# Loading W_i in two parts, the first ahead of x's second half

**Trace summary.** One profiled execution on the slowest core, in us unless ns is written; L12 is line 12 of the kernel. 1 busy time (PEld: TensorE's weight loads), 2 busy tenths in 40 slices (PEclk: granted clock), 3 DMA queues, 4 the chain that ended last, 5 costly groups with the idle time before them and its releaser, 6 DMA issues.

```text
span 90.9 us, 1041 instructions; the slowest of 8 cores (80.4 to 90.9 us)
## 1 busy us (share of the span) xinstructions
PE 86.4 (95%) x347; PEld 68.6 (75%) x347; DVE 70.4 (77%) x101; ACT 62.5 (69%) x88; POOL 17.4 (19%) x52
## 2 busy tenths in 40 slices
PE   3999999999999999999999999999999999999970
PEld 3998983446888888888888888888888873688860
DVE  0398999959976954999997989994719999699060
ACT  6019699498859299798679999179489899850000
POOL 4007987850082000083000000000000000000000
PEclk9999998888888888888888888888888888888888
DMA  2924977287810150000000000000000000000524
GB/s 14 309 87 115 266 195 238 80 214 206 320 46 0 44 187 4 0 0 4 0 7 0 0 0 0 0 0 0 0 0 0 0 0 0 0 0 7 231 86 145
DMA packets 3141, 6.37 MB, mean 70 GB/s; under 512 B 448, under 2 KB 704, under 8 KB 3136
## 3 DMA queue, kind: packets, MB, share of 16 engines
q1 hardware_dynamic: 3136, 6.31, 24.4%
HBM read 5.26 MB, written 1.05 MB: 69 GB/s over the span
## 4 chain that ended last, share of the span: by engine, by line
PE 88%; DMA 4%; DVE 2%; ACT 1%; SPq 0%; issue 0%
PE psA L336 34%; PE psB L336 31%; PE psC L336 12%; PE psA L546 5%; PE psC L546 5%; DMA x_in<-x 4%; PE psC L378 1%; DVE stats L820 1%; DVE xn L840 1%; PE psB L369 0%; DVE acc L962 0%; ACT w_hi L631 0%; SPq L300 0%; ACT std L637 0%; ACT xt_hi L644 0%
## 5 line engine op out<-in xcount | busy, mean ns | idle before, releaser
L902 DVE SCALAR_TENSOR_TENSOR y<-psA,par,y 128x511 f32<-128x511 f32 (+2 forms) x18 | 12.5, 739 | 0.2
L738 ACT ACT_TABLE_LOAD x7 | 9.0, 1283 | 0.8 <-PEq L1189 0.7
L336 PE MATMUL psB<-y_hi,w_lo 128*128 128x512 f32 x18 | 7.8, 433 | 0.0
L336 PE MATMUL psB<-y_hi,w_hi 128*128 128x512 f32 x18 | 7.8, 433 | 0.0
L336 PE MATMUL psB<-ident 128*128 128x128 f32 x28 | 5.7, 385 | 1.5 <-POOL minus_half L1130 1.5
L336 PEld LDWEIGHTS psB<-ident 128*128 128x128 f32 x28 | 5.3, 291 | 1.5 <-POOL minus_half L1130 1.5
L336 PE MATMUL psA<-y_hi,w_hi 128*128 128x512 f32 x18 | 6.1, 433 | 0.0
L336 PE MATMUL psA<-y_hi,w_lo 128*128 128x512 f32 x18 | 6.1, 433 | 0.0
L336 PE MATMUL psB<-y_lo,w_hi 128*128 128x512 f32 x18 | 5.7, 433 | 0.0
L879 DVE SCALAR_TENSOR_TENSOR mixed<-mixed,par,xt 128x512 f32<-128x512 f32 x8 | 5.5, 746 | 0.1
L820 DVE BATCH_NORM_STATS2 stats<-x_in 128x6 f32<-128x256 f32 x8 | 3.0, 417 | 3.0 <-DMA x_in<-x 2.9
(11 more groups left out here) (162 smaller groups left out, 224.3 us busy)
## 6 DMA issues: line engine op xcount, KB each, us to landing
x_in<-x SPq DMA_DIRECT2D x4, 256.0 KB, 3.7
x_in<-x_t SPq DMA_DIRECT2D x2, 512.0 KB, 6.1
z<-weights SPq DMA_DIRECT2D x2, 384.0 KB, 4.6
w_full<-weights SPq DMA_DIRECT2D x3, 256.0 KB, 5.6
out_t<-acc SPq DMA_DIRECT2D x3, 256.0 KB, 2.4
a<-weights SPq DMA_DIRECT2D x1, 576.0 KB, 7.2
hb<-weights SPq DMA_DIRECT2D x1, 576.0 KB, 5.4
w_full<-weights SPq DMA_DIRECT2D x1, 384.0 KB, 7.8
```

Source lines behind the costliest of these rows:

```text
L336: return nc.tensor.matmul(dst, lhs, rhs, start=start, stop=stop)
L738: nc.scalar.activation(table_probe[:, 1 + n:2 + n], table_probe[:, 0:1], function)
L902: V.scalar_tensor_tensor(out=y[:, c, late:T], in0=u_psum[:, c, 0:T - late], scalar=pcol("conv_w", c * TAPS + n), in1=y[:, c, late:T], op0= ...
```

**Old kernel.**

| what | value |
|---|---|
| time, median of 3 runs | 93.22 us (93.11 to 93.48) |
| the profiled execution's own time | 93.11 us |
| its span on the slowest core, core 7 | 90.9 us |
| spans of cores 0 to 5 / cores 6 and 7 | 80.4 to 80.8 / 90.8 and 90.9 us |
| mean granted TensorE clock, cores 0 to 5 / 6 and 7 | 0.996 to 1.000 / 0.839 and 0.838 |
| busy: TensorE, VectorE, ScalarE, GpSimd | 95%, 77%, 69%, 19% of the span |
| chain that ended last: TensorE, DMA, VectorE, ScalarE | 88%, 4%, 2%, 1% |
| HBM traffic | 5.26 MB read, 1.05 MB written, 69 GB/s over the span |

**Reference program.**

```python
xn   = (x - mean(x)) / sqrt(var(x) + 1e-5)              # x: 1024 x 256
gate = xn @ Wg.T;  u = xn @ Wi.T                        # Wi, Wg: 384 x 256
y    = causal_conv4(u) + conv_b
ig   = sigmoid(y @ lru_Wi.T + lru_bi);  rg = sigmoid(y @ lru_Wg.T + lru_bg)
alpha = exp(-8 * softplus(lam) * rg);  beta = sqrt(1 - alpha**2 + 1e-6)
h_t  = alpha_t * h_{t-1} + beta_t * ig_t * y_t
hawk = (gelu(gate) * h) @ Wo.T
xr, xk = mixes of xn and of xn one token earlier, by mu_r and mu_k
rwkv = sigmoid(xr @ W_r.T) * (square(relu(xk @ W_k.T)) @ W_v.T)
out  = x + hawk + rwkv
```

**Modification.** W_i is loaded by two transfers of 192 KB, one for each half of the input channels, each with a semaphore of its own; the first is issued between the two halves of x, the second behind them. ScalarE takes the first transposed part of x and rounds the first part of W_i ahead of the root of x's second half, and the second parts behind it. The first load behind W_i, W_g, waits for both transfers.

```diff
-        w_loaded = {n: sem(f"w_loaded_{n}") for n in WCOL}
+        w_loaded = {n: sem(f"w_loaded_{n}") for n in WCOL if n != "Wi"}
+        wi_loaded = sems("wi_loaded", KD)
...
+            def load_input_weight(k):
+                sp_eng.dma_start(raw["Wi"][:, k * H:(k + 1) * H], stored("Wi")[:, k * H:(k + 1) * H]
+                                 ).then_inc(wi_loaded[k], 16)
+
...
             load_x(A, 0)
+            load_input_weight(0)
             load_x(A, 1)
-            load_weight("Wi")
+            load_input_weight(1)
             sp_eng.dma_start(par[:, :], params).then_inc(p_loaded, 16)
-            sp_eng.wait_ge(w_loaded["Wi"], 16)
+            for k in range(KD):
+                sp_eng.wait_ge(wi_loaded[k], 16)
             load_weight("Wg")
...
             def round_weight_part(name, k):
                 _, K, n = WCOL[name]
-                act.wait_ge(w_loaded[name], 16)
+                act.wait_ge(wi_loaded[k], 16)
...
             deviation(0)
+            take_xt_high(0, 0)
+            round_weight_part("Wi", 0)
             deviation(1)
-            for k in range(KD):
-                take_xt_high(0, k)
-                round_weight_part("Wi", k)
+            take_xt_high(0, 1)
+            round_weight_part("Wi", 1)
             take_xt(0, half_tokens[0])
```

**Outcome.** The edit saved 8.2% of the run time.

The changed kernel took 85.58 us (median of 4 executions, 84.93 to 86.13) beside 93.25 us of the kernel before (4 executions, 93.11 to 93.48): ratio 0.918, 95% interval 0.909 to 0.927. Later measurements on three chips show that this ratio compares executions under unequal clocks; the two that hold both kernels find the changed one 2.5 and 3.1% slower at the same level of the clock.

What follows compares the result with a forecast made beforehand. TensorE, 88% of the last-ending chain, was taken to keep any delay from x's path to the end; x's later landing and the root's later place on ScalarE move its low pass about 1.1 us: 93.2 + 1.1 = 94.3 us, range 93.7 to 94.7.

Steps and rivals of the forecast that it cites:

- The sum: Whole kernel: 93.2 us before plus a delay of 1.1 us kept to the end, giving 94.3 us.
- the chain ahead of the steady stretch: Before u's first projection: waits go over x and VectorE's in-order work, not W_i; a delay there is kept to the end.
- The landing of x's second half: Start of kernel: 192 KB of W_i ahead delay it 0.7 us (0.5 to 0.85), from 4.89 to 5.6 us.
- The order on ScalarE: Second half's root, now behind one take (0.37) and one rounding (0.51): about 0.4 us even without a later landing.
- The first product of u: TensorE's start on u, at 7.85 us: hardly moves, while the low pass of x moves by about 1.1 us.
- The rival that the prediction named: x's second half not delayed, ScalarE's idle time used, u's first product 0.4 us earlier: 92.8 us; faster by over 0.5%: 0.04.

**Why the prediction was wrong.**

The prediction said 94.3 us, 1.1 more than the 93.2 before; measured were 85.58 us.

**The step that failed: the clock taken as given.** The sum set the change's delay on top of 93.2 us, as if 93.2 were the kernel's own time. It is the time of a pair of cores whose granted clock falls to 0.81 at about 12.5 us; the profile before showed it (cores 6 and 7: 90.8 and 90.9 us at 0.84, cores 0 to 5: 80.4 to 80.8 at 1.00) and the prediction did not ask whether it would come again. In the compared measurement all 4 executions before were at 93 us and none of the changed kernel's 4 had a core under 0.97. In later measurements the same kernel before took 83.3 us on two chips, with 93 us in 2 of 13 and 1 of 17 executions; on a third chip it took 93.27 us in 11 of 11, and there the changed kernel had such pairs in 6 of 6 and took 95.47. The main cause of the measured gain is this: the clock level is worth about 10 us, and the two kernels were timed at different levels. The change's own effect is about +2.4 us at full clock (medians 85.59 against 83.23 without the one execution at the low level; ratio 1.031, 1.026 to 1.037) and +2.2 us at 0.81 (95.47 against 93.27; ratio 1.025, 1.023 to 1.028). That is twice the 1.1 us forecast, so the sum was also short at equal clock.

Whether the change had a part in the clock of the compared runs is only partly known. On the third chip 41 of 44 pairs were at the low level before the change and 13 of 24 after it, so the change does go with fewer pairs; a kernel with before's order on ScalarE and the early 192 KB of W_i as 64 partitions' whole rows, where x landed as late, had 9 of 24. Why is not shown. That TensorE's pause ahead of the transposes does it was tried and does not hold: with 15 instead of 10 warm-up products in the changed kernel no pair fell in 4 executions, and the kernel before with 7 warm-up products, and so with a pause, had one fall in 4. That x's late landing spreads the cores apart (the first product of W_k starts at 12.5 to 13.2 us before, 13.9 to 14.9 after), and that this has to do with the clock, was not tested. Three of the four executions before are the ones of the table of the kernel before, and it is not on record on which chips these and the changed kernel's four ran. So the share of the change in that result stays open.

**The direction of the change's own effect was right.** The prediction said that the chain ahead of the steady stretch goes over x and VectorE's order, not over W_i, and that a delay there is kept to the end. At full clock core 0's first pass over the low part of x moved by 1.76 us (10.04 to 11.80), the first product of W_k by 1.83 (12.95 to 14.78) and the span by 2.2.

**The landing of x's second half was mis-sized.** It was put 0.7 us later, by the rate between x's two halves; it came about 1.5 us later (on core 0 the reciprocal behind it moved by 1.46, on the eight cores by 0.7 to 1.9), and the last x packets, which had started at 3.6 to 4.6 us, started at 5.2 to 6.2. The 192 KB do not only take their own time: x's last packets now come behind a lull in the traffic that used to fall into W_i. Halving the number of packets ahead at equal bytes did not bring x back. What makes the lull is open.

**The order on ScalarE was sized about right.** The second half's root now stands behind one rounded copy of x and one rounding of W_i, and that was put at 0.4 us and more. Alone, with x landing as before, it cost 0.4 us (ratio 1.0043, 0.9996 to 1.009, not clear of zero). With the loads moved, the way from the first transposes to the first product of W_k is 7.2 us in the changed kernel and 6.8 with before's order, on seven cores of each profiled execution, those at full clock. On core 0 the landing's 1.46 and this 0.4 make up the 1.83 by which W_k moved. In the whole time the 0.4 cannot be seen: before's order took 86.1 us and the change's 85.6, on different chips.

**A term was missing: half the clock behind a pause, on some cores.** TensorE now pauses 0.5 to 1.5 us between its warm-up and the transposes, and can then run at half the pace for a while. In the compared measurement's profiled execution this was core 3 alone: its eight small products behind the transposes took 1.92 us instead of 1.06, and u's first product moved by 1.96 us (7.79 to 9.75). In two later profiled executions of the changed kernel it was six and five of the eight cores, behind pauses of 0.8 to 2.2 us. That such a pause costs by itself is shown by 7 instead of 10 warm-up products in the kernel before: 2.1% (0.8 to 3.3) with x on time. How much of the 2.4 us it makes is not shown; with the pause filled on most cores the changed kernel was still 2.4% slower (1.8 to 2.9).

**The first product of u moved.** The prediction let it hardly move. On core 0, at full clock, it moved by 1.03 us (8.08 to 9.11), since its transposes came 1.44 later (6.13 to 7.57) and only 0.4 of that was slack.

The rival that the prediction named, u's first product 0.4 us earlier for 92.8 us, is not what happened: the first product came early only with ScalarE's order alone (7.45 against 8.08), and nothing was gained by it.

**What to carry to other kernels.**

Before adding a delay to a measured time, look at the granted clock of every core: where one pair explains the slowest core, forecast the full-clock time and the chance of each level apart, and compare kernels only at the same level. Moving a small load ahead of a large one that heads the chain can cost more than its bytes: here 192 KB put the large one's tail behind a lull, and it landed 1.5 us later instead of the 0.7 forecast. Where warm-up products are cut to an expected arrival, anything that delays the arrival can bring half the clock on some cores as well.

**What the runs showed of the hardware.**

**The clock falls by pairs of cores.** In every execution with a fall it was cores 0 and 1, 2 and 3, 4 and 5, or 6 and 7 that ran at 0.81 to 0.88 on the mean, 0.81 once fallen, often with the other pair of the die at 1.00, as in the profile before. The Trainium skill, "TensorE: Matmul & The Clock Gate", in its note on the peak-current limiter (section "Seeing it yourself"), has 13/16 of the clock, which the 0.81 here agrees with, and says it takes "the whole die" once a third core of it starts dense matmuls. Here it took one pair alone, and with eight cores busy it did not come at all in 16 of 17 executions on one chip; the measurement decides.

**How often it falls differed between chips.** The kernel before met it in 2 of 13, 1 of 17 and 11 of 11 executions on three chips, each measured in one sitting.

**Half the clock after a short pause.** Core 5 of the changed kernel on the third chip (columns: stretch, length, busy us of TensorE, its weight loads, VectorE, ScalarE, GpSimd, then granted clock, DMA share, GB/s):

```profile
6.00:7.40 1.40, 0.00 (x0) 0.00 (x0) 0.91 (x4) 0.00 (x0) 0.09 (x1) 1.00 0.12 34
7.40:9.50 2.10, 2.05 (x13) 1.87 (x13) 1.21 (x6) 1.36 (x5) 1.93 (x6) 0.74 0.55 142
9.50:11.50 2.00, 2.00 (x11) 2.00 (x11) 2.00 (x5) 1.32 (x4) 1.76 (x4) 0.50 1.24 272
11.50:13.50 2.00, 2.00 (x18) 2.00 (x17) 1.98 (x4) 1.98 (x4) 1.75 (x4) 0.92 0.73 231
```

The engine was idle for 1.78 us up to 7.45; the granted clock went to 0.50, the level of 1.2 GHz, while it was busy again, and was back at 1.00 within the last stretch. The Trainium skill, "TensorE: Matmul & The Clock Gate", section "What's actually happening", has the half clock as the default of an idle array, which activity lifts; the trace of this core agrees, with the fall coming only after the pause had ended. On core 3 of the same execution a like pause (1.35 us) left the clock at 1.00. On cores 0, 1, 2 and 4 the eight small products behind the pause took 1.92 us, while the profile's rows go on to read 1.00: a pace of half the clock is not always seen in the granted clock, and the length of equal instructions has to be compared as well.
